# First expert tiles drawn into the last shared block, and the last block's scatters, pads and second tile table spread over later tiles

**Profiler page.** The page is one execution under the profiler, slowest core; times in us unless marked ns, Lnnn a source line. Parts: engine busy times, 40 slices in busy tenths (PEclk is TensorE's granted clock), DMA queues, the critical chain, the costliest instruction groups (busy, mean ns, idle before and its releaser), DMA issues.

```text
span 1457.7 us, 37596 instructions
## 1 busy us (share of the span) xinstructions
PE 1366.9 (94%) x11076; PEld 1148.5 (79%) x11076; DVE 1035.9 (71%) x4620; ACT 947.4 (65%) x3316; POOL 683.3 (47%) x830
## 2 busy tenths in 40 slices
PE   3899999999999999998699999999889999999997
PEld 2788888888888888886588888878767878887786
DVE  2699999999999999998477777787643444444443
ACT  1688888889888898888455555545334444444443
POOL 3223332233322332320245454455478888887787
PEclk9799999999999999999799999999989999999999
DMA  1010000110000010000022222222336666666565
GB/s 54 13 26 25 26 21 18 26 26 25 21 19 25 25 25 18 23 24 6 8 78 84 80 90 78 74 79 93 119 79 99 100 100 98 101 99 100 100 97 77
DMA packets 66867, 83.12 MB, mean 57 GB/s; under 512 B 10192, under 2 KB 59760, under 8 KB 66544
## 3 DMA queue, kind: packets, MB, share of 16 engines
q0 software_dynamic: 32384, 47.29, 17.3%
q1 hardware_dynamic: 34288, 33.43, 8.2%
HBM read 33.94 MB, written 46.74 MB: 55 GB/s over the span
## 4 chain that ended last, share of the span: by engine, by line
PE 32%; POOL 9%; DMA 4%; issue 4%; DVE 2%; ACT 1%; POOLq 0%; ACTq 0%; DVEq 0%
PE gate_ps L1088 6%; PE up_ps L1088 6%; PE out_ps L1100 6%; POOL out L984 6%; PE gate_ps L1148 5%; DMA out<-silu,xs 4%; PE out_ps L1172 3%; POOL hid L971 2%; PE misc_ps L1054 2%; PE misc_ps L1047 1%; PE up_ps L1161 1%; PE aux_ps L1070 1%; POOL expert_rows L941 0%; PE aux_ps L1134 0%; PE misc_ps L1134 0%
## 5 line engine op out<-in xcount | busy, mean ns | idle before, releaser
L659 ACT ACTIVATE probs<-probs,neg_max 128x128 f32<-128x128 f32 x1024 | 396.5, 391 | 23.7 <-DVE recip L484 15.2
L984 POOL DMA_INDIRECT out<-silu,xs x140 | 220.6, 1576 | 37.4 <-issue 22.1
L476 DVE CUSTOM_DVE_ANT_0 probs<-scores_ps,mask 128x128 f32<-128x128 f32 x1024 | 228.1, 281 | 11.4 <-issue 11.0
L1148 PE MATMUL gate_ps<-ffn_hi,xT 128*128 x560 | 212.2, 420 | 3.4 <-DVE xT L1425 3.4
L228 POOL TENSOR_TENSOR rstd<-var_eps,minus_half 128x2 f32<-128x2 f32 x32 | 23.2, 725 | 403.7 <-DVE var_eps L533 403.7
L659 ACT ACTIVATION_READ_ACCUMULATOR probs<-probs,neg_max 128x1 f32 x1024 | 194.4, 190 | 0.0
L344 PE MATMUL turn_ps<-ident,probs 128*128 128x128 f32 x1024 | 150.7, 281 | 9.2 <-ACT probs L659 6.7
L941 POOL DMA_INDIRECT expert_rows<-rows,slot_int x128 | 125.9, 984 | 39.5 <-issue 30.3
L344 PEld LDWEIGHTS turn_ps<-ident,probs 128*128 128x128 f32 x1024 | 114.7, 142 | 29.6 <-issue 25.4
L1536 ACT ACTIVATE silu<-gate_ps 128x256 f32<-128x256 f32 x140 | 54.0, 385 | 123.2 <-PE gate_ps L1148 123.2
L1432 DVE TENSOR_TENSOR hid<-gate_ps,silu 128x256 f32<-128x256 f32 x140 | 59.4, 424 | 104.0 <-ACT silu L1536 103.9
(11 more groups left out here) (196 smaller groups left out, 3640.4 us busy)
## 6 DMA issues: line engine op xcount, KB each, us to landing
xs<-expert_rows SPq DMA_DIRECT2D x140, 132.0 KB, 2.6
out<-h SPq DMA_DIRECT2D x16, 512.0 KB, 2.9
piece<-in_ffn_w SPq DMA_DIRECT2D x32, 144.0 KB
out<-silu,xs POOLq DMA_INDIRECT x140, 3.9
expert_rows<-rows,slot_int POOLq DMA_INDIRECT x128, 2.4
probs<-in_attn_w SPq DMA_DIRECT2D x1, 1024.0 KB, 5.2
emb_rows<-in_emb,idx_pair POOLq DMA_INDIRECT x64
a_rows<-in_lora_a,idx_pair POOLq DMA_INDIRECT x64
```

What stands on the lines that cost most here:

```text
L476: last = nc.vector.tensor_tensor_reduce(probs[:, 4 * g + j, :], scores_ps[g][:, j * P:(j + 1) * P], mask[:], 1.0, NEVER, ALU.add, ALU.min, ...
L659: last = nc.scalar.activation(probs[:, j, :], probs[:, j, :], ACT.Exp, bias=neg_max[:, j:j + 1], scale=-1.0, accum_out=sums[:, j:j + 1])
L984: nc.gpsimd.indirect_dma_start(out=out_d, out_offset=at, in_=silu[:, t % 2, D:2 * D], in_offset=None, compute_op=ALU.add).then_inc(result_ ...
L1148: mm = nc.tensor.matmul(gate_ps[t % 2][:].rearrange("p (w n) -> p w n", w=2), xT[:, 0, a, k, at:at + P], both_w[b][:, :, k, bass.ds(column ...
```

**Timings so far.**

| Profiled execution | Before |
|---|---|
| time of this execution, us | 1459.4 |
| span in the profile, us | 1457.7 |
| TensorE (PE) busy | 1366.9 us, 94% |
| VectorE (DVE) busy | 1035.9 us, 71% |
| ScalarE (ACT) busy | 947.4 us, 65% |
| GpSimd (POOL) busy | 683.3 us, 47% |
| chain that ended last | PE 32%, POOL 9%, DMA 4%, issue 4% |
| GpSimd: result scatter-add (L984) | x140, mean 1576 ns |
| GpSimd: row scatter (L941) | x128, mean 984 ns |
| GpSimd: start of a result scatter to start of the operation behind it, where that waits | about 1.03 us |
| GpSimd: a pad's number (L945) and its scatter (L964), with the gaps, among the tiles | about 2.06 us |

**Task.**

```python
h = tok(x); h = h + attn(layernorm(h)); xf = layernorm(h)          # 8192 tokens x 256
scores = sigmoid(xf @ router_w.T); sb = scores + correction_bias   # 16 experts, 4 groups of 4
# a group's score is the sum of its two best sb; the 2 best of 4 groups stay,
# and of their 8 experts the 4 with the best sb; weights are scores / (sum + 1e-20)
shared = (silu(xf @ shared_gate_w.T) * (xf @ shared_up_w.T)) @ shared_down_w.T   # 512 hidden
g, u = einsum("sc,ech->esh", xf, gate_w), einsum("sc,ech->esh", xf, up_w)        # 64 hidden each
routed = einsum("esh,ehc->sc", silu(g) * u * combine.T[:, :, None], down_w)
return h + shared + routed
```

**Patch.** TensorE turns tile 0 behind the last shared block's fourth up product, takes the gate and up products of tile 0 before that block's last down product, and waits before turning tile 1 only until VectorE has read the slot numbers that lie in the same bank. VectorE splits the last block's routing into pieces that stand behind tiles 1 to 4. GpSimd's row scatters of the last block, eight, and the seven pads of the second part stand behind every second tile from tile 9. The counts' sum of the second part moves to the turn of tile 7, and the second table is computed in five pieces behind tiles 8, 10, 12, 14 and 16. The seven pads of the first part, which stood before one block's scatters, are spread over three blocks (three, two, two). In the diff, the split of `weigh_and_place` into five functions and of `tile_table` into five is cut short; their operations are the same.

```diff
--- before.py
+++ after.py
@@ -69,6 +69,9 @@
 XS = 8
 BUFS = 3
 STEPS = 20
+LATE_ROWS = 9
+ENDS_TILE = 7
+PADS_IN_BLOCK = {A_GROUPS + 1: (0, 1, 2), A_GROUPS + 2: (3, 4), A_GROUPS + 3: (5, 6)}
 TABLE_STEPS = 13
 CONSTS = 37
 
@@ -842,7 +845,7 @@
     score_ps = aux_ps[:, 0:GT * E]
     slot_ps = aux_ps[:, 64:64 + GT * EG].rearrange("p (t g) -> p t g", t=GT)
     tile_ps = (misc_ps, aux_ps)
-    end_ps = [aux_ps[:, 96 + 4 * a:100 + 4 * a] for a in range(2)]
+    end_ps = [aux_ps[:, 96:100], aux_ps[:, D:D + EG]]
 
     const_in, consts_set, pad_numbered, cast = (sem("const2_in"), sem("consts_set"), sem("pad_numbered"),
                                                 sem("consts2_cast"))
@@ -928,7 +931,7 @@
                                   ).then_inc(row_numbered, 1)
             pool.wait_ge(row_numbered, g + 1)
 
-        def scatter(g, k):
+        def label(g, k):
             b = g % BUFS
             if k == 0:
                 pool.wait_ge(slots_ready, g + 1)
@@ -936,10 +939,18 @@
                 pool.wait_ge(first_in, GT * 16 * (g + 1))
             nc.gpsimd.tensor_copy(rows[:, b, :, D:ROW], labels[:, b, k]).then_inc(labelled, 1)
             pool.wait_ge(labelled, 2 * g + k + 1)
-            for t in range(GT):
-                at = bass.IndirectOffsetOnAxis(ap=slot_int[:, b, k, t:t + 1], axis=0)
-                nc.gpsimd.indirect_dma_start(out=rows_d, out_offset=at, in_=rows[:, b, t, :],
-                                             in_offset=None).then_inc(scattered[b] if k else first_in, 16)
+
+        def scatter_row(g, k, t):
+            b = g % BUFS
+            at = bass.IndirectOffsetOnAxis(ap=slot_int[:, b, k, t:t + 1], axis=0)
+            nc.gpsimd.indirect_dma_start(out=rows_d, out_offset=at, in_=rows[:, b, t, :],
+                                         in_offset=None).then_inc(scattered[b] if k else first_in, 16)
+
+        def scatter(g):
+            for k in range(2):
+                label(g, k)
+                for t in range(GT):
+                    scatter_row(g, k, t)
 
         def number_pad(n, a, x):
             nc.gpsimd.iota(pad[:, ROW_AT:ROW_AT + 1].bitcast(I32), pattern=[[0, 1]], base=OTHER_ROW[a] + x * P,
@@ -1012,25 +1023,30 @@
         nc.gpsimd.iota(counter[:], pattern=[[1, TILE_MAX]], base=0, channel_multiplier=0,
                        allow_small_or_imprecise_dtypes=True).then_inc(consts_set, 1)
         pool.wait_ge(consts_set, CONSTS)
-        for g in range(GROUPS + 1):
+        for g in range(GROUPS):
             if g > 0:
                 number_rows(g - 1)
             if g < GROUPS - 1:
                 root(g + 1)
-            if g == A_GROUPS + 1:
-                for x in range(PADS_PER_PART):
-                    scatter_pad(0, x)
+            for x in PADS_IN_BLOCK.get(g, ()):
+                scatter_pad(0, x)
             if g > 0:
-                scatter(g - 1, 0)
-                scatter(g - 1, 1)
+                scatter(g - 1)
             if g < DUMMIES:
                 lay_dummy(g)
+        number_rows(GROUPS - 1)
         for t in range(ALL_TILES):
             weigh_mid(t)
             if t >= 2:
                 scatter_result(t - 2)
-            if 3 <= t < 3 + PADS_PER_PART:
-                scatter_pad(1, t - 3)
+            late = (t - LATE_ROWS) // 2
+            if t >= LATE_ROWS and (t - LATE_ROWS) % 2 == 0 and late < 2 * GT + PADS_PER_PART:
+                if late % GT == 0 and late < 2 * GT:
+                    label(GROUPS - 1, late // GT)
+                if late < 2 * GT:
+                    scatter_row(GROUPS - 1, late // GT, late % GT)
+                else:
+                    scatter_pad(1, late - 2 * GT)
         scatter_result(ALL_TILES - 2)
         scatter_result(ALL_TILES - 1)
 
@@ -1115,6 +1131,10 @@
                     number(g)
                 need(pe, hid_done, SHARED * g + p - 1)
                 up_or_gate(g, parity, CH_ROUTED + p, up_w, up_ps[p % 2]).then_inc(up_done, 1)
+                if p == 3 and not following:
+                    pe.wait_ge(scored, GROUPS)
+                    pe.wait_ge(tabled, 1)
+                    turn_tile(0)
                 if p >= 2 and following:
                     turn_x(g + 1, 1 - parity, p - 2)
                 if p > 0:
@@ -1130,6 +1150,10 @@
         def turn_tile(t):
             pe.wait_ge(tile_in[t % XS], 16 * (t // XS + 1))
             need(pe, tile_lo, t - 1)
+            if t == ENDS_TILE:
+                sum_up(1)
+            if t == ENDS_TILE + 2:
+                pe.wait_ge(table_step, TABLE_STEPS + 1)
             for k in range(KC):
                 mm = nc.tensor.transpose(tile_ps[t % 2][:, k * P:(k + 1) * P], xs[:, t % XS, k * P:(k + 1) * P],
                                          ident[:])
@@ -1181,19 +1205,16 @@
         pe.wait_ge(consts_set, CONSTS)
         for g in range(GROUPS):
             block_of(g)
-        down(GROUPS - 1, SHARED - 1)
-
-        pe.wait_ge(scored, GROUPS)
-        pe.wait_ge(tabled, 1)
-        turn_tile(0)
-        pe.wait_ge(shared_added, 2 * GROUPS)
         columns = {0: expert_column(0)}
+        pe.wait_ge(silu_done, SHARED * GROUPS - 1)
         for t in range(ALL_TILES):
             gate_and_up(t, columns)
             if t == 0:
-                sum_up(1)
-                pe.wait_ge(table_step, TABLE_STEPS + 1)
+                pe.wait_ge(step, STEPS * (GROUPS - 1) + 15)
                 turn_tile(1)
+                down(GROUPS - 1, SHARED - 1)
+            if t == 2:
+                pe.wait_ge(shared_added, 2 * GROUPS)
             if t >= 2:
                 result(t - 2, columns.pop(t - 2))
             if t + 2 < ALL_TILES:
@@ -1298,29 +1319,43 @@
             mark(tt(chosen, candidates[:, :, 0:E], chosen, ALU.is_gt))
             settle()
 
-        def weigh_and_place(g):
-            a, b = part(g), g % BUFS
-            mark, settle = steps_from(g, 14)
+        def weigh(g):
+            mark, _ = steps_from(g, 14)
             dve.wait_ge(slots_done, g + 1)
             dve.wait_ge(normed, g + 1)
             tt(weight[:], score[:], chosen, ALU.mult)
             nc.vector.tensor_reduce(taken[:], group_on[:].rearrange("p t g -> p g t"), AX_X, ALU.add)
             mark(tt(slots[:], slot_ps, group_on[:], ALU.mult))
+
+        def reduce_slots(g):
+            a = part(g)
+            mark, settle = steps_from(g, 15)
             settle()
             nc.vector.tensor_reduce(total[:], weight[:], AX_X, ALU.add)
             tt(count[:, a, :], count[:, a, :], taken[:], ALU.add).then_inc(counted, 1)
             nc.vector.tensor_reduce(last_slot[:], slots[:], AX_X, ALU.max)
...
@@ -1364,58 +1399,103 @@
                 read_ends(0)
             rank_groups(g, g + 2 if g + 2 < GROUPS else None)
             if g == A_GROUPS:
-                tile_table(0)
+                count_tiles(0)
+                end_tiles(0)
+                pass_groups(0)
+                jump_groups(0)
+                number_tiles(0)
             hidden(g, 2)
             if following:
                 low_x(g + 1, 1 - parity, 0)
             low_hidden(g, 2)
             choose(g)
+            if not following:
+                weigh(g)
             hidden(g, 3)
             if following:
                 low_x(g + 1, 1 - parity, 1)
+            else:
+                low_tile(0)
             low_hidden(g, 3)
-            weigh_and_place(g)
+            if following:
+                weigh(g)
+                reduce_slots(g)
+                place(g)
+                combine_weights(g)
+                label_weights(g)
 
         def read_ends(a):
             dve.wait_ge(ends_done, a + 1)
+            if a:
+                dve.wait_ge(tile_turned, ENDS_TILE + 1)
             nc.vector.tensor_scalar(pad_slot[:, a, 1, :], end_ps[a], own_row[:, 0:1], float(P), ALU.add, ALU.add)
             nc.vector.tensor_scalar(pad_slot[:, a, 0, :], end_ps[a], own_row[:, 0:1], None, ALU.add
                                     ).then_inc(pads_ready, 1)
             tt(entries[:], end_ps[a][0:1, :], region_base[:, a, :], ALU.subtract).then_inc(table_step, 1)
 
-        def tile_table(a):
-            n = TILES[a]
-            done = [TABLE_STEPS * a + 1]
...
@@ -1449,19 +1529,35 @@
         low_x(0, 0, 1)
         for g in range(GROUPS):
             block_of(g)
-        finish(GROUPS - 1)
-        low_tile(0)
-        read_ends(1)
         for t in range(ALL_TILES):
             mid(t)
             if t == 0:
                 low_tile(1)
+                finish(GROUPS - 1)
             if t + 2 < ALL_TILES:
                 low_tile(t + 2)
             if t >= 1:
                 low_mid(t - 1)
+            if t == 1:
+                reduce_slots(GROUPS - 1)
+            if t == 2:
+                place(GROUPS - 1)
+            if t == 3:
+                combine_weights(GROUPS - 1)
             if t == 4:
-                tile_table(1)
+                label_weights(GROUPS - 1)
+            if t == ENDS_TILE - 1:
+                read_ends(1)
```

(77 more changed lines are left out.)

**After the run.** The edit saved 0.58% of the run time.

The changed kernel takes 1447.68 us (median of 7 runs, 1446.51 to 1451.93), against 1457.44 us before (1453.96 to 1460.88): ratio 0.9942, 95% interval 0.9926 to 0.9958, so 6 to 11 us faster. The profiled execution took 1449.41 us with a span of 1447.7 us. One execution further down, of the kernel with the weave undone, fell into a slow state (2141.25 us at a granted clock of 0.56) and is left out of that run's ratio.

A forecast was written before the change was run, and what follows sets the result against it. The prediction took TensorE to set the pace, with holes from GpSimd's order and the pads. About 10 us from the hand-over and 4 from the late scatters, the rest under 1, sum to about 14: 1444 us, range 1438 to 1453.

The forecast's parts named there:

- The hand-over: Last shared block to expert tiles: nearly all idle time and the lower clock's cost regained, less new fill, about 10 us gained.
- 7.8 us of idle time: TensorE's idle time from 1045 to 1066 us, at the hand-over, of which nearly all was expected back.
- the lower clock: TensorE's granted clock of 0.80 from 1045 to 1066 us, put at a cost of about 3 us.
- new pipeline fill: At the hand-over, a new cost of about 1 us, taken off the expected gain.
- put GpSimd first: At the hand-over, GpSimd's order makes the hole: tile 0's weighting stands behind eight row scatters; TensorE waits 2.39 us.
- The tiles with late scatters: Eight row scatters and seven pads, two tiles each: 4 to 5 us lost in place of 9, about 4 gained.
- GpSimd's slack: Some 0.9 us free per steady tile, so a row scatter fits in two tiles and a pad overruns by about 0.3.
- The second table in pieces and the earlier pads over three blocks: Second table split up and earlier pads in blocks where TensorE never waited: the end moves by less than 1 us.
- The other side: Fifteen scatters at 1.2 us each lose 18 us instead of 9; with a worse hand-over about 1459 us.

**Why the prediction was right, and which step of it failed.**

The main cause of the gain is the hand-over from the last shared block to the expert tiles: from the last block's scores to the first result addition it took 37.6 and 38.2 us in two traces of the kernel before, and 25.2 us after. Part of it is given back: fourteen of the fifteen late scatters lie in 30 tiles whose bound is GpSimd and which take 91.6 us instead of 80.3 and 81.8, against 8.2 us saved where the seven pads stood before; and the end is 3.5 us longer. Between two traces whose first 710 us agree to 0.8 us (spans 1454.0 and 1447.7) the terms are -12.9 for the hand-over, -8.4 and +9.8 for the two groups of tiles, +3.5 for the end, and +1.7 for all other stretches, in sum -6.3 us. The medians give -9.8 us, the interval 6 to 11.

That the time, 1447.68 us, came within the forecast range (1438 to 1453 around 1444) is in part luck: the hand-over gave 2 to 3 us more than forecast, and this covered some of what the tiles gave less (1.4 to 3.1 us lost, where 4 were to be gained) and of the end, which was not foreseen.

**The hand-over, forecast as a gain of about 10 us (7.8 us of idle time and about 3 that the lower clock cost, less 1 of new pipeline fill): right, with 12 to 13 us.** Before, TensorE worked 29.8 of the 37.6 us at a mean granted clock of 0.87; after, it works all 25.2 us at 1.00, with about as many matmuls (155 and 154 records). So 7.8 us are the idle time and 4.6 us are what the same work took longer, and no new fill shows. In windows of 1 us the clock before stood at 0.50, which is 1.2 GHz, the lower of TensorE's two levels, from 1055 to 1060 and from 1065 to 1067 us, behind waits that ended at 1052.4 (2.8 us) and 1063.3 (2.4 us); after, it stays at 2.4 GHz throughout.

The forecast put GpSimd first: its eight scatters stood ahead of the first weighting. In the trace before, that wait is 2.4 of the 7.8 idle us. The longest, 2.8 us, ended with VectorE, which finished the last block's routing and added up its output before it made the operand of tile 0 (1047.5 to 1051.7 us), and the first fall of the clock came behind this one. With the weave alone undone (tile 0's turn and products behind the last down product again) TensorE was idle for 3.1 us, the clock stayed at 1.00, and the stretch took 30.6 us, against 25.2 to 27.1 in five traces with the weave. So the weave gives 3 to 5 us, and the other 7.0 to 7.6 belong to the scatters and the routing moved out of the way, together with the clock that no longer falls; no run separates the scatters from the routing.

**The tiles with late scatters, forecast as 4 to 5 us lost in place of 9, a gain of 4: wrong.** The step that failed is GpSimd's slack: "A steady tile leaves GpSimd some 0.9 us". It was worked out from 1.03 us between the start of a result addition and the start of the next operation. But where work is waiting for GpSimd, the weighting that starts 1.05 us behind an addition takes 1.18 us instead of 0.61, and a further scatter starts only 1.88 us behind the addition (1107.21 to 1109.09). A tile needs about 2.4 us of GpSimd then, not 1.8, of the 2.7 us that TensorE gives it. The trace before already had such a pair, behind its last pad:

```profile
1098.75 1.59 POOL L984 DMA_INDIRECT out<-silu,xs  x1 [0.17 <-DMA out<-silu,xs]
1099.79 1.20 POOL L971 TENSOR_TENSOR hid<-hid,xs 128x256 f32<-128x256 f32 x1
```

Two tiles with a row scatter take 6.09 us and with a pad 6.26, where two steady ones take 5.43 (141.05 / 52 x 2): 0.66 and 0.83 us each, together about 11 us (8 x 0.66 + 7 x 0.83) in place of 4 to 5. In the rows an addition lasts 1.57 us and lands 3.8 us after its issue, and a scatter behind it starts 0.30 us behind the row's end; so it is the 1.57 us, and not the 1.03, that had to be counted as GpSimd's. The Trainium skill, Perfetto Trace Analysis, section "DMA Instruction — SWDGE (GPSIMD)", says that such a transfer's end in the profile is the moment when the last of GpSimd's cores has written its descriptors, not when the data have moved; the trace agrees, with 1.57 us in the row and 3.8 us to the landing.

That it is engine time was shown twice. With the late scatters moved to every sixth tile and fifteen multiplications of 128x512 numbers put on GpSimd in their old places, the 30 tiles took 92.3 us against 84.4 without the multiplications, with no transfer added. With four result buffers instead of two and the late scatters behind every second tile, the 30 tiles kept their 91.4 us, and TensorE waited there for GpSimd's weighting itself.

**More distance between the scatters helps only in part.** The forecast counted on two tiles for each. Behind every sixth tile, where GpSimd's mean time suffices, a late scatter still cost about 0.60 us in 52 tiles with eight of them (145.9 us against 141.1). Some of it goes through a loop: the delayed result addition lands late, ScalarE's copy waits for its buffer, and the next tile's cast stands behind the copy. Four result buffers took 2.7 of these 4.8 us away, but nothing of the like in the 30 tiles ahead of them, where a late scatter still cost about 0.6 us; that part stays open.

**The second table in pieces and the earlier pads over three blocks, forecast at under 1 us: right.** From the first to the last block's scores 316.5 and 316.3 us before, 315.9 after. The pieces of the table lie in the 30 tiles whose time GpSimd's rows account for, so no cost of theirs shows.

**The other side, each of the fifteen scatters at 1.2 us, did not come.** They cost 0.66 and 0.83 us.

**Not foreseen: the end.** From the start of the last result addition to the end of the span 4.6 and 4.9 us before, 8.4 after. It is shown as a property of the program, in two traces of before and six of the changed kernel and its variants, and it is an instruction DRAIN of GpSimd that lasts 8.4 us instead of 4.6 and 4.8; why is open.

**What to carry to other kernels.**

Work moved off a critical hand-over has to be weighed again where it lands: count the receiving engine's time per period from rows in which it is saturated, where operations that overlapped with a transfer's tail show their full length. Here the trace of before already had a pair of such rows. Spreading such work lets an engine catch up, but a delay can still pass through a loop of two buffers behind it, so look for the loop's slack too. When a trace of after is some microseconds ahead at a point that the change doesn't touch, look at the granted clock up to there, take a second trace of before, and compare stretches rather than spans. Compare medians of different runs by their ratio to the kernel before, taken in the same runs.

**What the runs showed that was not expected.**

- An operation on GpSimd that isn't a transfer starts about 1.05 us behind the start of a result addition whose own row lasts 1.57 us, and then shows 1.18 us for a weighting that takes 0.61 alone; a transfer behind a transfer starts 1.88 us behind it.
- Four result buffers instead of two made tiles without any late scatter faster, 135.9 us instead of 141.1 for 52 tiles, although TensorE was busy for 97.9 of 100 us there (1200 to 1300) with two. With four it was busy for all 100, with 610 matmul records instead of 587, so the gain of 3.7% is more than the 2.1% that were idle.
- At the end of the span GpSimd's DRAIN lasts 8.4 us in the changed kernel and 4.6 to 4.8 in the kernel before, the last 5 us and about 1 us of it with no transfer and no busy engine.
- The time up to the first block's scores, in code that no kernel here changes, went from 709 to 713 us with the time that TensorE spent at the lower clock, 31 to 34 us against 44.
